# Channel sums in two fp32r passes, and another order of loads, copies and stores

## Chip, core and metric

One core of a Trainium2 chip runs the whole program. The metric is the device time of one execution in microseconds (us). The kernel before took 2388.77 us, the median of three runs (2387.86 to 2395.18).

## What is computed

The reference, cut to what matters. x is 16 images of 768 channels by 32x32 positions, all in float32:

```python
# layer 0
h = to_rows(gn(x)) @ W1.T + b1                    # gn: 32 groups, over group and space
h = gelu(layernorm(h, g1, beta1))                 # over the 768 channels, eps 1e-6
h = gelu(layernorm(h @ W2.T + b2, g2, beta2))
x = x + from_rows(h @ W3.T + b3)
# layer 1
g = gn(x)
x = x + g * hardsigmoid(g.mean((2, 3)) @ LW.T + Lb)[:, :, None, None]
```

## The kernel before

**Jobs and roles.** An image is held as 128 partitions x 6 channel planes x 1024 positions, the positions in two tiles of 512. Eight pairs of images (a, b) go through six jobs each, 48 jobs in all; job n has role n % 6. Roles 0 and 1 multiply images a and b by W1, roles 2 and 3 by W2, roles 4 and 5 by W3. W1 and W2 are done by a Strassen-like scheme in 7 steps (fast jobs), W3 in 8 plain steps. A step is 27 products of 128x128 by 128x512: for each of 3 contraction planes (c = 0, 1, 2) and each of 3 output planes there are three fp32r passes, high weights by high input, low weights by high input, high weights by low input (lines 655, 657, 658). Below, (r, k) is step k of a job of role r.

**Operands.** `high` (L725, ScalarE) rounds an input block to fp32r in `a_hi`; `low` (L1016, VectorE) forms the rest in `a_lo`. `t_sum` (L1042, VectorE) makes the input sums of the scheme. `copy_out` (L702, ScalarE) and `add` (L1051, VectorE) take products out of PSUM and free their banks.

**The layer norm of job n is finished during job n + 1.** The weights are centred, so only the sum of squares over channels is needed. `square` (L715, ScalarE) squares a block of three planes, `square_sum` (L1065, VectorE) adds three planes at a time into `sqsum`, and `ln_sum` (L569, TensorE) sums `sqsum` over the 128 partitions: one fp32 product with a column of ones per position tile, so two for each of the 32 fast jobs. `small_at` says where they stand in TensorE's order: tile 0 ahead of plane 2 of step 2, tile 1 ahead of plane 1 of step 3 of job n + 1. Then `ln_var` (L733, ScalarE) reads the sum, SyncE moves it (`turn_var` L438), GpSimd takes the power, SyncE stores it to DRAM (`store_rstd` L443) and reads it back over all partitions (`spread_rstd` L451), VectorE multiplies (`normalise` L1076), ScalarE applies gelu (L741).

**Order.** There is no scheduler: each engine's order is written out by hand in `job_fast` and `job_plain`, step by step, and each waits on semaphores in that order. SyncE's is the loop at the end of its block. It issues nearly all loads: a weight chunk of 1152 KB per step into one of four slots (`load_chunk` L418, three steps ahead), the images (`load_x` L382), rows of LW for the gate (`load_lw` L474), means (`spread_means` L455, L460). Before the load of image b of the next pair `load_x` waits until an earlier image's output is stored. ScalarE scales finished image parts by the gate (`excite` L757) and issues their stores (`send` L764). VectorE computes the gate (`squeeze` L1168, `gate` L1175 to L1184); for image b of the pair before this falls into roles 0 and 1. Output space is reused: `t_sum(n, 2)` in role 2 waits for the first half of such a store, `copy_out(n, 1)` in role 2 for the second.

## Time and profile before

| | |
|---|---|
| median of three runs | 2388.77 us |
| profiled execution, own time | 2390.72 us |
| its span, first to last instruction | 2389.0 us |
| mean granted TensorE clock | 0.985 |
| busy: TensorE / VectorE / ScalarE / GpSimd | 96 / 78 / 58 / 5 % |
| DMA, mean over the span | 233 GB/s |

Busy shares are means over stages with different limits; a matmul's end is modelled, so consecutive matmuls overlap in the records and what a stretch costs is read from their starts. An idle time of an engine is shown together with what ended it.

### The profile page before, as it was taken

What the parts mean: (1) busy time and instruction counts of PE and PEld (TensorE: products, weight loads), DVE (VectorE), ACT (ScalarE), POOL (GpSimd) and SP (SyncE); (2) the same over time, 40 slices, a digit from 0 to 9 for tenths busy, and PEclk for the clock granted to TensorE, in tenths of its full rate; (3) what the DMA queues carried; (4) which work ended last, traced back from release to release, by engine and by line L of the source; (5) the groups of instructions that cost most, each with busy time, mean ns of one, the idle gap of its engine ahead of it and who ended that gap; (6) DMA issues with size and microseconds to landing.
All of it is one profiled execution on the core that took longest, in us unless ns stands there. A gap on an engine that the chain in (4) does not pass through costs nothing.

```text
span 2389.0 us, 26311 instructions
## 1 busy us (share of the span) xinstructions
PE 2289.3 (96%) x9876; PEld 1826.0 (76%) x9876; DVE 1852.1 (78%) x2209; ACT 1374.2 (58%) x1480; POOL 108.7 (5%) x108
## 2 busy tenths in 40 slices
PE   5889999999999999999999999999999999999995
PEld 4667787777877777777887678777787777877784
DVE  7878688886887868786878868788688786878755
ACT  4666535773367724776357653576535773368621
POOL 0000000000000000000000000000000000000000
PEclk8999999999999999999999999999999999999997
DMA  6687757767576757675586565856757776567642
GB/s 234 222 299 244 262 190 287 227 239 254 195 261 226 259 191 258 237 265 205 193 306 255 183 220 197 337 195 218 261 193 286 242 240 238 207 249 255 249 148 106
DMA packets 174990, 557.55 MB, mean 233 GB/s; under 512 B 32400, under 2 KB 40848, under 8 KB 141584
## 3 DMA queue, kind: packets, MB, share of 16 engines
q1 hardware_dynamic: 149168, 507.60, 60.2%
q10 hardware_dynamic: 25696, 48.26, 5.6%
q8 instruction: 79, 1.29, 0.2%
q14 instruction: 47, 0.39, 0.1%
HBM read 483.94 MB, written 71.74 MB: 233 GB/s over the span
## 4 chain that ended last, share of the span: by engine, by line
PE 53%; issue 19%; DVE 11%; DMA 10%; ACT 4%; POOL 1%; SPq 0%; ACTq 0%; DVEq 0%; POOLq 0%
PE products L655 17%; PE products L657 17%; PE products L658 17%; DMA wr<-w_dram 3%; DMA out<-grp 3%; PE small L569 2%; ACT grp L757 2%; DVE xstat L1107 1%; DVE a_lo L1016 1%; DVE grp L1042 1%; DVE grp L1090 1%; DMA r_dram<-scal 1%; DVE sq L1168 1%; DMA m_dram<-scal 1%; DMA m_all<-m_dram 1%
## 5 line engine op out<-in xcount | busy, mean ns | idle before, releaser
L655 PE MATMUL products<-a_hi,wr 128*128 128x512 f32 x3168 | 1254.8, 396 | 36.7 <-DMA wr<-w_dram 22.4
L657 PE MATMUL products<-a_hi,wr 128*128 128x512 f32 x3168 | 1239.6, 391 | 0.0
L658 PE MATMUL products<-a_lo,wr 128*128 128x512 f32 x3168 | 1237.8, 391 | 0.0
L655 PEld LDWEIGHTS products<-a_hi,wr 128*128 128x128 f32 x3168 | 598.5, 189 | 221.3 <-issue 72.8
L725 ACT ACTIVATE a_hi<-grp 128x1536 fp32r<-128x1536 f32 x288 | 427.2, 1486 | 516.4 <-PE products L658 269.1
L1016 DVE TENSOR_TENSOR a_lo<-grp,a_hi 128x1536 fp32r<-128x1536 f32 x288 | 504.9, 1753 | 279.1 <-ACT a_hi L725 271.7
L658 PEld LDWEIGHTS products<-a_lo,wr 128*128 128x128 f32 x3168 | 597.8, 189 | 126.5
L657 PEld LDWEIGHTS products<-a_hi,wr 128*128 128x128 f32 x3168 | 598.2, 189 | 118.9
L741 ACT ACTIVATE grp<-grp,vec 128x512 f32<-128x512 f32 x384 | 284.2, 806 | 98.0 <-DVE grp L1076 97.8
L702 ACT ACTIVATE grp<-products,vec 128x512 f32<-128x512 f32 x384 | 236.8, 678 | 25.4 <-DMA out<-grp 15.0
L1042 DVE TENSOR_TENSOR grp<-grp 128x1536 f32<-128x1536 f32 x128 | 224.2, 1752 | 30.5 <-DMA out<-grp 27.7
L1076 DVE TENSOR_TENSOR grp<-grp,bc 128x1536 f32<-128x1536 f32 x128 | 220.7, 1750 | 32.2 <-DMA bc<-r_dram 32.2
L715 ACT ACTIVATE sq<-grp 128x1536 f32<-128x1536 f32 x128 | 189.3, 1479 | 42.0 <-DVE grp L1051 41.7
L1051 DVE TENSOR_TENSOR grp<-products,grp 128x1536 f32<-128x1536 f32 x96 | 168.2, 1752 | 54.7 <-PE products L658 49.4
L1065 DVE TENSOR_TENSOR sqsum<-sqsum,sq 128x512 f32<-128x512 f32 x256 | 176.7, 690 | 8.3 <-DVEq L1071 1.7
L757 ACT ACTIVATE grp<-grp,scal 128x1024 f32<-128x1024 f32 x90 | 106.5, 1232 | 87.7 <-DVE scal L1184 85.2
L984 POOL TENSOR_TENSOR scal<-scal 128x4 f32<-128x4 f32 x64 | 89.0, 1390 | 1429.4 <-DMA scal<-bc 1429.4
L1090 DVE SCALAR_TENSOR_TENSOR grp<-products,vec,grp 128x512 f32<-128x512 f32 x192 | 131.5, 739 | 21.0 <-PE products L658 21.0
L733 ACT ACTIVATE bc<-small,scal 1x512 f32<-1x512 f32 x64 | 43.0, 672 | 174.6 <-PE small L569 171.8
L1099 DVE BATCH_NORM_STATS2 ystat<-grp 128x6 f32<-128x512 f32 x192 | 119.6, 678 | 0.0
L749 ACT ACTIVATE grp<-grp,scal 128x1536 f32<-128x1536 f32 x61 | 98.7, 1664 | 9.3 <-DVE scal L1153 9.3
L1116 DVE BATCH_NORM_STATS2 xstat<-grp 128x6 f32<-128x512 f32 x108 | 66.2, 675 | 12.2 <-DMA grp<-in_x 12.2
(101 smaller groups left out, 547.7 us busy)
## 6 DMA issues: line engine op xcount, KB each, us to landing
wr<-w_dram SPq DMA_DIRECT2D x249, 1152.0 KB, 8.2
grp<-in_x SPq DMA_DIRECT2D x64, 768.0 KB, 12.8
grp<-in_x SPq DMA_DIRECT2D x32, 1536.0 KB, 13.5
out<-grp ACTq DMA_DIRECT2D x60, 768.0 KB, 10.2
xs<-in_x SPq DMA_DIRECT2D x42, 512.0 KB, 5.7
bc<-r_dram SPq DMA_DIRECT2D x64, 256.0 KB, 5.1
xs<-in_L_conv_W SPq DMA_DIRECT2D x35, 384.0 KB, 14.3
sq<-in_L_conv_W SPq DMA_DIRECT2D x32, 384.0 KB, 12.8
```

Source lines behind the costliest of these rows:

```text
L655: nc.tensor.matmul(acc, hi, a_hi[:, a, c, :], start=(fresh and c == 0), stop=False, skip_group_check=True)
L657: nc.tensor.matmul(acc, lo, a_hi[:, a, c, :], start=False, stop=False, skip_group_check=True)
L658: mm = nc.tensor.matmul(acc, hi, a_lo[:, a, c, :], start=False, stop=(c == HALF - 1), skip_group_check=True)
L702: nc.scalar.activation(dst[:, o, :], products[:, HALF * banks(n, k) + o, :], ACT.Identity, bias=bias[layer][:, c:c + 1], scale=1.0).then_i ...
L715: nc.scalar.activation(sq[:, no % 2], block(target(n), i), ACT.Square).then_inc(sq_ready, 1)
L725: nc.scalar.activation(a_hi[:, m % OPS], operand(n, j), ACT.Copy).then_inc(hi_ready, 1)
L741: g = nc.scalar.activation(t[:, o, :], t[:, o, :], ACT.Gelu, bias=bet[layer][:, c:c + 1], scale=gam[layer][:, c:c + 1])
L1016: nc.vector.tensor_tensor(a_lo[:, m % OPS], operand(n, j), a_hi[:, m % OPS].bitcast(F32), ALU.subtract) \
L1042: nc.vector.tensor_tensor(*args, ALU.subtract).then_inc(t_made, 1)
L1051: nc.vector.tensor_tensor(t, products[:, HALF * g:HALF * (g + 1), :], t, ALU.add).then_inc(add_ready, 1)
L1065: op = nc.vector.tensor_tensor(total, a, b, ALU.add)
L1076: nc.vector.tensor_tensor(t, t, bc[:, tile, :].unsqueeze(1).to_broadcast([P, HALF, TOK]), ALU.mult) \
```

## The change

**The channel sum.** `ln_sum` no longer multiplies `sqsum` in fp32. ScalarE rounds it to fp32r (`ln_high`, new), VectorE subtracts that from it (`ln_low`, new), and TensorE does two fp32r passes into the same PSUM row. There is one buffer for each part. For tile 0 the pair stands one plane earlier than the old sum. `ln_high` stands behind `square(n - 1, 3)` and `high(n, 3)` on ScalarE, `ln_low` ahead of `t_sum(n, 3)` and of `add(n, 0)` on VectorE. `square_sum` loses its wait for an earlier sum.

**SyncE.** From pair 1 on, in roles 1 to 3, the chunk of step 2 is issued ahead of `turn_var` and that of step 3 in step 4, between `store_rstd` and `spread_rstd` of tile 1. The load of image b moves from the end of role 5 to step 2 of role 0, behind that step's chunk.

**ScalarE.** Three of the gate's `excite` pieces in roles 1 and 2 each stand one place earlier, and so does the send behind them; the first plane of `copy_out(n, 2)` goes ahead of the first gelu of step 4.

```diff
@@ small_at
-        found += [(2, 2, ("ln0", n - 1)), (3, 1, ("ln1", n - 1))]
+        found += [(2, 1, ("ln0", n - 1)), (3, 1, ("ln1", n - 1))]
@@ SyncE
                         if k == 2:
+                            if fast(n) and q > 0:
+                                load_chunk(chunk_at(n, 2) + LEAD)
                             turn_var(n - 1, 0)
...
                             store_rstd(n - 1, 1)
+                            if fast(n) and q > 0:
+                                load_chunk(chunk_at(n, 3) + LEAD)
                             spread_rstd(n - 1, 1)
...
-                    if fast(n):
+                    if fast(n) and not (q > 0 and r > 0 and k in (2, 3)):
...
-                    if (r, k) == (5, 8) and nxt:
-                        load_x(2 * q + 3)
+                    if (r, k) == (0, 2) and q > 0:
+                        load_x(2 * q + 1)
@@ TensorE, ln_sum
-                pe.wait_ge(sq_used, 4 * fasts(n) + tile + 3)
-                nc.tensor.matmul(small[0:1, :], ones[:, 0:1], sqsum[:, tile, :], start=True, stop=True).then_inc(ln_made, 1)
+                pe.wait_ge(ss_high, 2 * fasts(n) + tile + 1)
+                nc.tensor.matmul(small[0:1, :], ones_r[:], ss_hi[:], start=True, stop=False)
+                pe.wait_ge(ss_low, 2 * fasts(n) + tile + 1)
+                nc.tensor.matmul(small[0:1, :], ones_r[:], ss_lo[:], start=False, stop=True).then_inc(ln_made, 1)
@@ ScalarE
+            def ln_high(n, tile):
+                act.wait_ge(sq_used, 4 * fasts(n) + tile + 3)
+                wait(act, ln_made, 2 * fasts(n) + tile)
+                nc.scalar.activation(ss_hi[:], sqsum[:, tile, :], ACT.Copy).then_inc(ss_high, 1)
...
                         if r == 2 and q > 0:
-                            excite(2 * q - 1, 3, 4)
+                            excite(2 * q - 1, 4, 5)
                         high(n, 2)
                         if late:
                             square(n - 1, 3)
+                            ln_high(n - 1, 0)
...
                         if r == 2 and q > 0:
-                            excite(2 * q - 1, 4, 5)
+                            excite(2 * q - 1, 5, 6)
+                            send(2 * q - 1, 1)
                         high(n, 3)
                         if late:
+                            ln_high(n - 1, 1)
                             ln_var(n - 1, 0)
-                        if r == 2 and q > 0:
-                            excite(2 * q - 1, 5, 6)
-                            send(2 * q - 1, 1)
...
                             high(n, 6)
+                            copy_out(n, 2, range(1))
                             gelu(n - 1, 0)
...
                         square(n, 2)
+                        if r == 1 and q > 0:
+                            excite(2 * q - 1, 3, 4)
@@ VectorE
+            def ln_low(n, tile):
+                dve.wait_ge(ss_high, 2 * fasts(n) + tile + 1)
+                wait(dve, ln_made, 2 * fasts(n) + tile)
+                nc.vector.tensor_tensor(ss_lo[:], sqsum[:, tile, :], ss_hi[:].bitcast(F32), ALU.subtract) \
+                    .then_inc(ss_low, 1)
...
                     if k == 2:
+                        if late:
+                            ln_low(n - 1, 0)
                         t_sum(n, 3)
...
                     if k == 3:
+                        if late:
+                            ln_low(n - 1, 1)
                         if r == 0:
                             gn_var(1, prev)
                         add(n, 0)
```

TensorE at step 3 of a fast job, around the sum of tile 1: the last products of plane 0, the sum, the first products of plane 1. Before:

```order
L655 MATMUL products<-a_hi,wr 128x512 [waits e_ready]
L657 MATMUL products<-a_hi,wr 128x512
L658 MATMUL products<-a_lo,wr 128x512
L569 MATMUL small<-sqsum,ones 1x512 [waits sq_used,ln_read]
L655 MATMUL products<-a_hi,wr 128x512
```

After:

```order
L666 MATMUL products<-a_hi,wr 128x512 [waits e_ready]
L668 MATMUL products<-a_hi,wr 128x512
L669 MATMUL products<-a_lo,wr 128x512
L578 MATMUL small<-ss_hi,ones_r 1x512 [waits ss_high,ln_read]
L580 MATMUL small<-ss_lo,ones_r 1x512 [waits ss_low]
L666 MATMUL products<-a_hi,wr 128x512
```

One fp32 product that waited for VectorE's running sum became two products, the first behind ScalarE's rounding and the second behind VectorE's subtraction.

VectorE in steps 1 and 2 of role 1, from the input sum of step 1 to that of step 2. Before (L1042 `t_sum`, L1065 `square_sum`, L1016 `low`, L1168 the last row of `squeeze`):

```order
L1042 TENSOR_TENSOR grp<-grp 128x1536 [waits t_made,prepped]
L1065 TENSOR_TENSOR sqsum<-sqsum,sq 128x512 [waits sq_step,sq_ready]
L1065 TENSOR_TENSOR sqsum<-sqsum,sq 128x512 [waits sq_step] x2
L1016 TENSOR_TENSOR a_lo<-grp,a_hi 128x1536 [waits sq_used,hi_ready]
L1168 SCALAR_TENSOR_TENSOR xs,scal<-xs,m_all 128x768 [waits lw_loaded5]
L1042 TENSOR_TENSOR grp<-grp 128x1536 [waits t_made]
```

After (L1065, L1086, L1039, L1196, in the same order, and L1098 `ln_low`):

```order
L1065 TENSOR_TENSOR grp<-grp 128x1536 [waits t_made,prepped]
L1086 TENSOR_TENSOR sqsum<-sqsum,sq 128x512 [waits sq_step,sq_ready]
L1086 TENSOR_TENSOR sqsum<-sqsum,sq 128x512 [waits sq_step] x2
L1039 TENSOR_TENSOR a_lo<-grp,a_hi 128x1536 [waits sq_used,hi_ready]
L1196 SCALAR_TENSOR_TENSOR xs,scal<-xs,m_all 128x768 [waits lw_loaded5]
L1098 TENSOR_TENSOR ss_lo<-sqsum,ss_hi 128x512 [waits ln_made,ss_high]
L1065 TENSOR_TENSOR grp<-grp 128x1536 [waits t_made]
```

The low part of tile 0 stands behind the whole work of step 1, the gate's row among it.

SyncE from the end of role 5 into role 0. Before (L418 weight chunk, L400 image for statistics, L382 image b, L474 rows of LW):

```order
L418 DMA wr<-w_dram 128x2304 [waits p_done]
L400 DMA xs<-in_x 128x1024 [waits xstat_ready]
L418 DMA wr<-w_dram 128x2304 [waits p_done]
L382 DMA grp<-in_x 128x3x512 [waits stored1,stored0]
L382 DMA grp<-in_x 128x3x512 x3
L418 DMA wr<-w_dram 128x2304 [waits p_done] x2
L474 DMA xs<-in_L_conv_W 128x768 [waits xstat_ready]
```

After (L423, L405, L387, L479):

```order
L423 DMA wr<-w_dram 128x2304 [waits p_done]
L405 DMA xs<-in_x 128x1024 [waits xstat_ready]
L423 DMA wr<-w_dram 128x2304 [waits p_done] x3
L387 DMA grp<-in_x 128x3x512 [waits stored1,stored0]
L387 DMA grp<-in_x 128x3x512 x3
L479 DMA xs<-in_L_conv_W 128x768 [waits xstat_ready]
```

Image b, with its wait for stored output, moved behind the chunks of steps 1 and 2 of role 0.

SyncE in steps 2 to 5 of role 1. Before (L438 `turn_var`, L443 `store_rstd`, L451 `spread_rstd`):

```order
L438 DMA scal<-bc 128x1x4 [waits ln_read]
L418 DMA wr<-w_dram 128x2304 [waits p_done]
L443 DMA r_dram<-scal 128x4 [waits rstd_ready]
L438 DMA scal<-bc 128x1x4 [waits ln_read]
L451 DMA bc<-r_dram 128x512 [waits z_ready,norm_ready,r_stored0]
L418 DMA wr<-w_dram 128x2304 [waits p_done]
L443 DMA r_dram<-scal 128x4 [waits rstd_ready]
L451 DMA bc<-r_dram 128x512 [waits z_ready,norm_ready,r_stored1]
L418 DMA wr<-w_dram 128x2304 [waits p_done] x5
```

After:

```order
L423 DMA wr<-w_dram 128x2304 [waits p_done] x3
L443 DMA scal<-bc 128x1x4 [waits ln_read]
L448 DMA r_dram<-scal 128x4 [waits rstd_ready]
L443 DMA scal<-bc 128x1x4 [waits ln_read]
L456 DMA bc<-r_dram 128x512 [waits z_ready,norm_ready,r_stored0]
L448 DMA r_dram<-scal 128x4 [waits rstd_ready]
L423 DMA wr<-w_dram 128x2304 [waits p_done]
L456 DMA bc<-r_dram 128x512 [waits z_ready,norm_ready,r_stored1]
L423 DMA wr<-w_dram 128x2304 [waits p_done] x6
```

The two chunks left their places between the small moves: one went ahead of all of them, the other behind the last small store.

## Rows read from the trace of the kernel before

**Rows 1.** TensorE's waits, 230 to 2330 us; us in total, times, longest.

```profile
PE products L655 <- DMA wr<-w_dram: 14.2, 10, 2.2
PE products L655 <- ACT grp L702: 8.6, 7, 1.6
PE small L569 <- DVE sqsum L1065: 3.0, 2, 2.0
```

**Rows 2.** Busy time by stretch; first value after POOL is the granted clock.

```profile
379.20:382.60 3.40, 3.40 (x10) 2.63 (x9) 3.15 (x4) 3.27 (x5) 0.00 (x0) 0.50 0.99 402
...
2096.10:2099.50 3.40, 3.40 (x10) 2.64 (x9) 2.66 (x3) 3.40 (x5) 0.00 (x0) 0.50 1.02 407
```

**Rows 3.** Timeline of TensorE, job 13, step 3: start us, us, instruction, count.

```profile
703.14 0.39 PE L658 MATMUL products<-a_lo,wr 128*128 128x512 f32 x1
...
703.82 0.39 PE L658 MATMUL products<-a_lo,wr 128*128 128x512 f32 x1
704.14 1.02 PE L569 MATMUL small<-sqsum,ones 128*1 128x512 f32 x2
...
705.66 0.39 PE L658 MATMUL products<-a_lo,wr 128*128 128x512 f32 x1
```

**Rows 4.** Timeline of SyncE's queue, job 24 (role 0), step 2.

```profile
1222.23 2.36 SPq L382 DMA_DIRECT2D grp<-in_x  x4
1224.63 1.12 SPq L418 DMA_DIRECT2D wr<-w_dram  x2
```

**Rows 5.** Timeline of SyncE's queue, job 19 (role 1), steps 4 and 5.

```profile
998.66 0.70 SPq L418 DMA_DIRECT2D wr<-w_dram  x1
1000.68 0.32 SPq L443 DMA_DIRECT2D r_dram<-scal  x1
1006.75 0.32 SPq L451 DMA_DIRECT2D bc<-r_dram  x1
```

**Rows 6.** VectorE's waits over the whole span.

```profile
DVE grp L1042 <- DMA out<-grp: 27.7, 7, 7.4
```

**Rows 7.** ScalarE's waits over the whole span.

```profile
ACT grp L702 <- DMA out<-grp: 15.0, 7, 2.7
```

**Rows 8.** Timeline, job 19, steps 1 and 2; 985.83 is the first product of plane 1.

```profile
982.61 2.14 DVE L1065 TENSOR_TENSOR sqsum<-sqsum,sq 128x512 f32<-128x512 f32 x3
...
984.13 1.47 ACT L715 ACTIVATE sq<-grp 128x1536 f32<-128x1536 f32 x1
...
984.90 1.76 DVE L1016 TENSOR_TENSOR a_lo<-grp,a_hi 128x1536 fp32r<-128x1536 f32 x1
...
985.83 0.39 PE L655 MATMUL products<-a_hi,wr 128*128 128x512 f32 x1
...
986.57 0.95 DVE L1168 SCALAR_TENSOR_TENSOR xs<-xs,m_all 128x768 f32<-128x768 f32 x1
...
987.45 1.75 DVE L1042 TENSOR_TENSOR grp<-grp 128x1536 f32<-128x1536 f32 x1
```

**Rows 9.** The same place in jobs 7 and 43, the first and last of seven.

```profile
413.23 0.39 PE L655 MATMUL products<-a_hi,wr 128*128 128x512 f32 x1
...
414.06 1.75 DVE L1042 TENSOR_TENSOR grp<-grp 128x1536 f32<-128x1536 f32 x1
...
2130.07 0.39 PE L655 MATMUL products<-a_hi,wr 128*128 128x512 f32 x1
...
2130.90 1.75 DVE L1042 TENSOR_TENSOR grp<-grp 128x1536 f32<-128x1536 f32 x1
```

**Rows 10.** Timeline, job 20 (role 2), steps 1 and 2.

```profile
1026.74 1.76 DVE L1042 TENSOR_TENSOR grp<-grp 128x1536 f32<-128x1536 f32 x1 [2.76 <-DMA out<-grp]
...
1031.02 0.39 PE L655 MATMUL products<-a_hi,wr 128*128 128x512 f32 x1
```

**Rows 11.** Timeline, job 21 (role 3), step 2.

```profile
1077.22 1.75 DVE L1042 TENSOR_TENSOR grp<-grp 128x1536 f32<-128x1536 f32 x1
...
1077.50 0.39 PE L655 MATMUL products<-a_hi,wr 128*128 128x512 f32 x1
```

More of the change, by code:

```diff
@@ L191, in program @@
         sqsum = sb("sqsum", [P, TILES, TOK])
+        ss_hi = sb("ss_hi", [P, TOK], F32R)
+        ss_lo = sb("ss_lo", [P, TOK], F32R)
+        ones_r = sb("ones_r", [P, 1], F32R)
         bc = sb("bc", [P, TILES, TOK])
@@ L309, in program @@
         b_read = sem("b_read")
+        ss_high = sem("ss_high")
+        ss_low = sem("ss_low")
         ln_made = sem("ln_made")
@@ L689, in _, with copy_out @@
         def _(act):
-            def copy_out(n, which):
+            def copy_out(n, which, planes=range(HALF)):
                 layer = role(n) // 2
@@ L698, in copy_out @@
                     act.wait_ge(stored[which], 32 * (2 * (n // 6)))
-                for o in range(HALF):
+                for o in planes:
                     act.wait_ge(p_done, done(n, k) - 2 + o)
@@ L865, in job_fast @@
                     if k == 5:
-                        copy_out(n, 2)
+                        copy_out(n, 2, range(1 if late else 0, HALF))
                         if late:
@@ L908, in job_plain @@
                             square(n - 1, 3)
+                            ln_high(n - 1, 0)
                     if r == 4 and k in (2, 3):
+                        if k == 2:
+                            ln_high(n - 1, 1)
                         ln_var(n - 1, k - 2)
@@ L1057, in square_sum @@
                 dve.wait_ge(sq_ready, 4 * fasts(n) + no + 1)
-                if first:
-                    wait(dve, ln_made, 2 * fasts(n) + tile - 1)
                 part = sq[:, no % 2]
@@ L1382, in job_plain @@
                         if r == 4:
+                            ln_low(n - 1, 0)
                             square_sum(n - 1, 3)
@@ L1389, in job_plain @@
                     if k == 3:
-                        if r == 5:
+                        if r == 4:
+                            ln_low(n - 1, 1)
+                        else:
                             gn_var(1, im)
@@ L1466, in _ @@
             low(0, 0)
+            nc.vector.tensor_copy(ones_r[:], ones[:, 0:1])
             low_w1(1)
```

## The prediction

> **What bounds the kernel now.** I first read TensorE's waits between 230 and 2330 us, that is without the start, where weights are turned, and without the end [rows 1]. In 2100 us TensorE waits only 25.8 us: 14.2 for weight chunks (ten times), 8.6 for ScalarE's `copy_out` (seven times), 3.0 for the running sums of squares (twice). So the time is the sum of what TensorE does, and an edit counts in two ways: it makes TensorE's stream shorter, or it makes or removes one of its waits. The second view is the granted clock of the stretches behind the chunk waits [rows 2]: three times after 230 us (the first and the last stand there) the clock stands at 0.50, the lower of its two levels, 1.2 GHz, for 3.4 us behind a wait of about 2 us. Ten products ran there; at the full rate it would be 15. The third view is the timeline of the other engines around the places where the new waits stand [rows 4 to 11].
>
> **The sum itself.** In an undisturbed stream a product follows the last after 0.227 us (703.14 to 703.82 is three of them) [rows 3]. From 703.82, before a channel sum, to 705.66, the third product behind it, 1.84 us pass, where three products take 0.68: one fp32 sum costs 1.16 us, 5.1 times an ordinary product. Its successor is two fp32r passes of the same 512 columns, whose price no row shows. From below it is two ordinary products, 0.45 us. From above, what the old sum pays over four products (1.16 - 0.91 = 0.25, for changing weights and kind) comes on top once: 0.70. I take 0.51, near the lower end, since the neighbours are fp32r too and their weights are loaded beside running products; so 0.65 us is saved per sum (0.46 to 0.71). There are two sums in each of four jobs of each of eight pairs, 64. In the first pair the path runs through the making of W2 and W3 on VectorE and SyncE, which get no shorter, so I count that pair as nothing (0 to 5 us). The other 56 give 56 x 0.65 = **36.4 us** (25.8 to 39.8).
>
> A page bears on the price. The rows say that an fp32 sum costs 5.1 ordinary products. The Trainium skill, "FP8 and Floating Point Precision", section TensorE Precision Notes, says that true FP32 takes 4 passes through the array. By that rule alone two of four passes go, 0.45 us each time, and the 56 sums would give 25.4 us, 11 less than by my value; no run here has yet shown an fp32r sum of this shape.
>
> **SyncE: image b and the chunks.** The load of image b waited at SyncE until 1222.23 for a stored output, and the chunks of steps 1 and 2 of role 0 stood behind it, issued at 1224.63 [rows 4]. The first of them is used three steps after its place, and TensorE waited for it at step 4 of role 0 in each of seven pairs; the half-clock stretches follow these waits. Now both chunks go first, as soon as their slots are free, the first some 8 us earlier (estimate: a step of 27 x 0.227 = 6.1 us and the 2.36 us of issuing image b), and image b is behind them. The wait goes. In roles 1 to 3 a chunk no longer stands ahead of the small moves of the layer norm: at 998.66 a chunk was issued, at 1000.68 the 2 KB store behind it, and its landing let the next instruction go only at 1006.75 [rows 5]. Now that store goes ahead of the chunk; `spread_rstd` and the chunks behind it come about 3 us earlier (estimate: the chunk's share of the 6.1 us). The chunk of step 3 moves later by about 2 us, to 1001 in this job, and is needed two steps on, near 1010: hidden, and the wait would be back if the store it now stands behind came 5 us later.
>
> **ScalarE.** The remaining chunk waits and the waits for `copy_out` lie in role 2, where `copy_out(n, 1)` waits for the second half of a store, 15.0 us in seven pairs [rows 7], and `copy_out(n, 2)` stands behind the first gelu. The send goes ahead of one `excite` piece and two other instructions, about 3 us sooner, against 2.7 us of longest wait; and the plane of `copy_out(n, 2)` that TensorE needs first goes ahead of the gelu. Behind the moved pieces stand as many instructions as before. I take all 25.8 us as gone, and the three slow stretches with 5 x 0.227 = 1.1 us each: **29.1 us**. From below I keep 20, if a third of the waits stays.
>
> **What the new parts cost.** `ln_high` is a third of the columns of the square ahead of it (1.47 us), `ln_low` has the shape of one running sum (2.14 / 3 = 0.71 us) [rows 8]. 64 of each are some 45 us of VectorE and 40 of ScalarE, beside TensorE's work unless TensorE waits. Where does it? In role 1, VectorE is busy without a gap: sums at 982.61, `low` at 984.90, the gate's row at 986.57, free at 987.45 [rows 8]. The square ends at 985.60, so the high part is there near 986.3. `ln_low` then ends near 988.2. TensorE comes to plane 1 at 985.83, does the high pass and stands from 986.06: a wait of 2.1 us where there was none. The start of the next VectorE work against plane 1 is +0.83, 1.61, 1.62, 2.03, 1.09, 2.04 and +0.83 us in the seven pairs (the first and last in [rows 9]), 1.44 in the mean; with 0.71 for the low part and less 0.23 for the high pass that is 1.9 us a pair. For tile 1 VectorE has 1.67 + 2.29 + 1.67 + 0.71 us and the gate's six small instructions between the two low parts, more than 6.3 us, against 27 products and two passes on TensorE, 6.6: 0 to 1 us more, I take 0.5. Queued behind `ln_low` are `t_sum(n, 3)` and `add(n, 0)`; TensorE waits for them through `low` and a bank two steps later, too far to be felt. Role 1: 7 x 2.4 = **16.8 us**.
>
> In role 2 VectorE's `t_sum(n, 2)` waits for the first half of a store, 27.7 us in seven pairs [rows 6], 2.76 of them in job 20 [rows 10]. Without it the chain 1.75 + 2.14 + 1.76 from 1023.98 ends at 1029.6, `ln_low` at 1030.3, ahead of plane 1 (1031.02). The store shares the DMA engines with the chunks; as these come some 3 us earlier in role 1, they are through earlier and I take the wait as gone: 0. In role 3 VectorE is free 0.28 us before plane 1 [rows 11]: 0.71 - 0.28 - 0.23 = 0.2 us, a little under **2 us** in seven pairs. In role 4 the sums end ahead of step 2; nothing. New waits of about 2 us can bring the half clock, as 3 of 7 did: for seven of them I take two stretches, **2.2 us**. Dropping the wait in `square_sum` frees nothing: no row has it late.
>
> **Sum.** 36.4 + 29.1 - 16.8 - 2 - 2.2 = 44.5 us, on an execution with a span of 2389.0 and 2390.72 us in all, 1.95 above the median of the three runs. A difference carries over: 2388.77 - 44.5 = **2344 us**.
>
> **Rivals.**
> *The stores stay late (15%).* If the first half of the store still lands as late, each of the seven pairs has 27.7 / 7 = 4.0 us of wait less the 0.9 us of room in job 20: 3.0 x 7 = 21 us and another slow stretch, 2366. For it: all chunks are still moved, only earlier.
> A page speaks for it. The waits on that store differ from pair to pair, up to 7.4 us [rows 6], though it is the same size each time. The Trainium skill, "DMA: Bandwidth & Descriptors", section Queues, rings and completion order, says that each DMA engine takes turns between its queues, packet by packet; then the store has its turn whatever SyncE has queued, and an earlier chunk would not help it. By that rule, this rival.
> *VectorE catches up (12%).* The gap that VectorE leaves ahead of the gate's rows closes, the low part of role 1 is there in time, and 16.8 + 2.2 us aren't paid: 2325.
> *The pair is no cheaper (7%).* If two fp32r passes with one column of weights cost what the fp32 sum does, the change doesn't do what it says at TensorE: 36.4 us less, 2381.
> *Slower (6%).* The one mechanism is the store in role 2. Gains are 65.5 us; role 1, role 3 and half clocks behind all 14 long waits (15.4) take 34.2. The rest is eaten from 31.3 / 7 = 4.5 us of stall a pair, a store wait of 5.4 us; at the longest seen, 7.4 in every pair, it is 7 x 6.5 = 45.5: 2403.
>
> **How the numbers follow.** Forecast 60% at 2344; by its own bounds (sum 25.8 to 44.8 with the first pair, waits 20 to 29.1, new waits 10 to 29) from 2325 to 2372. The range for 8 in 10 takes in the first two rivals and leaves out the last two and the ends: 2322 to 2370. A measurement of this kernel tells about 0.3% (7.2 us) from no change: faster 0.87 (forecast and two rivals), same 0.07 (the pair no cheaper, on the edge), slower 0.06.
>
> **What would show it.** After the change: around a channel sum three products and the pair in 1.1 to 1.4 us; no chunk wait in step 4 of role 0; in role 1 TensorE waiting about 2 us for the low part in step 2, none in role 4; no store wait at `t_sum` in role 2. I am wrong if the pair's spacing is 1 us or more, if the waits in role 2 stay, or if VectorE, late in role 1, hands its lateness on to the steps behind.

## The result, and the profile after

The changed kernel takes 2350.36 us in the median (2348.28 to 2353.81, four runs), the kernel before 2388.32 on the same chip: a ratio of 0.984, with an interval from 0.981 to 0.986. The forecast was 2344 in a range of 2322 to 2370. The profiled execution of the changed kernel took 2351.68 us with a span of 2349.9. Where a row below names a line, L666 to L669 are the products, L578 and L580 the two passes of the sum, L742 `ln_high`, L1098 `ln_low`, L1065 `t_sum`, L713 `copy_out`.

Of all waits between 230 and 2330 us, longest sum first, these are the rows of TensorE that answer to [rows 1] and one of VectorE, of the kernel after (line, what it waited for, us in total, times, longest). TensorE's rows left out belong to the end of the program:

```profile
PE small L580 <- DVE ss_lo L1098: 18.0, 19, 1.6
...
PE small L578 <- ACT ss_hi L742: 2.8, 5, 0.7
...
DVE grp L1104 <- DMA bc<-r_dram: 0.6, 1, 0.6
PE small L578 <- ACT bc L750: 0.5, 1, 0.5
```

Neither the chunks nor `copy_out` are left among them; the sum itself has taken their place. VectorE's and ScalarE's waits for the store [rows 6, 7] are gone too, as the page's list of groups shows: what stands behind the second bar is the idle time ahead of the group, 4.3 us each, and none of it is a DMA.

```profile
L713 ACT ACTIVATE grp<-products,vec 128x512 f32<-128x512 f32 x384 | 238.0, 678 | 4.3 <-PE products L669 4.2
L1065 DVE TENSOR_TENSOR grp<-grp 128x1536 f32<-128x1536 f32 x128 | 224.3, 1752 | 4.3 <-DVE sqsum L1086 3.2
```

Four places on the timeline of the kernel after (start us, us, engine, line; in brackets the idle time before it and what ended it). First a sum of tile 1 that waits for nothing, job 15, which answers to [rows 3]; then role 1 of job 19, which answers to [rows 8]; then role 2 of job 14; then job 1, in the first pair.

```profile
794.14 0.39 PE L669 MATMUL products<-a_lo,wr 128*128 128x512 f32 x1
794.36 0.40 PE L578 MATMUL small<-ss_hi,ones_r 128*1 128x512 f32 x1
794.60 0.40 PE L580 MATMUL small<-ss_lo,ones_r 128*1 128x512 f32 x1
794.83 0.39 PE L666 MATMUL products<-a_hi,wr 128*128 128x512 f32 x1
...
974.92 1.76 DVE L1039 TENSOR_TENSOR a_lo<-grp,a_hi 128x1536 fp32r<-128x1536 f32 x1
...
975.52 0.61 ACT L742 ACTIVATE ss_hi<-sqsum 128x512 fp32r<-128x512 f32 x1
...
976.27 0.39 PE L578 MATMUL small<-ss_hi,ones_r 128*1 128x512 f32 x1 [0.68 <-ACT ss_hi L742]
976.60 0.95 DVE L1196 SCALAR_TENSOR_TENSOR xs<-xs,m_all 128x768 f32<-128x768 f32 x1
...
977.47 0.69 DVE L1098 TENSOR_TENSOR ss_lo<-sqsum,ss_hi 128x512 fp32r<-128x512 f32 x1
...
978.22 0.43 PE L580 MATMUL small<-ss_lo,ones_r 128*1 128x512 f32 x1 [1.56 <-DVE ss_lo L1098]
978.44 0.63 PE L666 MATMUL products<-a_hi,wr 128*128 128x512 f32 x1
978.87 0.63 PE L668 MATMUL products<-a_hi,wr 128*128 128x512 f32 x1
...
744.43 2.30 ACTq L781 DMA_DIRECT2D out<-grp  x2
...
746.83 1.49 ACT L736 ACTIVATE a_hi<-grp 128x1536 fp32r<-128x1536 f32 x1 [2.43 <-PE products L669]
...
748.23 0.61 ACT L742 ACTIVATE ss_hi<-sqsum 128x512 fp32r<-128x512 f32 x1
748.35 1.76 DVE L1039 TENSOR_TENSOR a_lo<-grp,a_hi 128x1536 fp32r<-128x1536 f32 x1 [1.94 <-ACT a_hi L736]
...
750.03 0.69 DVE L1098 TENSOR_TENSOR ss_lo<-sqsum,ss_hi 128x512 fp32r<-128x512 f32 x1
...
750.77 0.39 PE L580 MATMUL small<-ss_lo,ones_r 128*1 128x512 f32 x1 [0.60 <-DVE ss_lo L1098]
...
101.35 1.50 DVE L1274 TENSOR_TENSOR xs<-grp,xs 128x384 fp32r<-128x384 f32 x3 [0.65 <-ACT xs L822]
102.76 0.68 DVE L1098 TENSOR_TENSOR ss_lo<-sqsum,ss_hi 128x512 fp32r<-128x512 f32 x1
```

From 794.14 to 794.83, 0.69 us, one product and the pair pass; a product takes 0.227, so the pair adds 0.46. In job 19 the high part is late by 0.68 us and the low part, behind VectorE's row for the gate, by another 1.56; the products behind it start 0.43 us apart instead of 0.227. That is the lower level of the clock, 1.2 GHz, as the stretch shows (the first value after POOL is the granted clock; the stretch takes in a little of what follows, so 0.52 and not 0.50), and it answers to [rows 2]:

```profile
978.60:982.00 3.40, 3.40 (x10) 2.63 (x9) 3.21 (x4) 1.57 (x2) 0.00 (x0) 0.52 0.00 0
```

In job 14 ScalarE issues the moved store at 744.43; this holds it for 2.30 us, `high(n, 3)` starts only then, and the high and low parts of tile 1 come late behind it. (The row of `high(n, 3)` puts its idle time down to a product, but the last one that it had to wait for, in step 1, had started at 740.9.) In job 1 the low part stands behind the making of W2, and TensorE stands still for 4.2 us, 3.3 of them for the low part.

The lengths of the jobs, from the start of each job's first product to that of the next, say where the time went. Sums over pairs 1 to 7, us (the two columns to the right are experiments, told below):

| | before | after | order alone | pair only in roles 2 to 4 |
|---|---|---|---|---|
| role 0 | 325.8 | 307.2 | 306.8 | 307.1 |
| role 1 | 316.4 | 329.3 | 316.4 | 316.4 |
| role 2 | 335.0 | 312.9 | 316.3 | 313.3 |
| role 3 | 316.3 | 306.9 | 316.3 | 306.9 |
| role 4 | 359.1 | 349.7 | 359.1 | 349.7 |
| role 5, with the end | 379.2 | 379.7 | 379.0 | 379.8 |
| all of pair 0 | 323.8 | 330.8 | 327.9 | 325.5 |

Pairs 1 to 7 became 46.2 us shorter and pair 0 became 7.0 longer, 6.3 of it in job 1. (Job 0, which has no channel sum, took 55.0 to 58.1 us in the kernels of this document, so a us or two of pair 0 says nothing.) A fast job with two sums and no wait takes 45.19 us with the old sum and 43.84 with the pair (role 3), so each of its two sums costs 0.68 less. By that floor role 1 could stand at 306.9; it stands 22.4 above it.

### The profile page after: what moved, and what is told of

Same layout as the page of the kernel before. It is cut to its first block, busy times and chain, and to the rows that moved or that the text cites. A ratio compares the mean times of both kernels' runs of the same rounds, so it can differ in the third digit from the quotient of the medians.

```text
span 2349.9 us, 26566 instructions
## 1 busy us (share of the span) xinstructions
PE 2248.3 (96%) x9876; PEld 1838.3 (78%) x9876; DVE 1891.5 (80%) x2274; ACT 1405.6 (60%) x1544; POOL 111.2 (5%) x108
## 4 chain that ended last, share of the span: by engine, by line
PE 60%; DVE 20%; issue 8%; ACT 5%; DMA 5%; ACTq 1%; SPq 0%; DVEq 0%; POOL 0%; POOLq 0%
PE products L666 20%; PE products L669 20%; PE products L668 19%; DVE grp L1065 4%; DVE a_lo L1039 3%; DVE sqsum L1086 2%; DMA m_dram<-scal 2%; ACT a_hi L736 1%; DVE grp L1074 1%; ACT grp L713 1%; DVE xs L1196 1%; DMA wr<-w_dram 1%; DMA m_all<-m_dram 1%; DVE grp L1104 1%; DVE grp L1118 1%
## 5 line engine op out<-in xcount | busy, mean ns | idle before, releaser
L666 PE MATMUL products<-a_hi,wr 128*128 128x512 f32 x3168 | 1247.0, 394 | 14.6 <-DMA wr<-w_dram 8.1
L669 PE MATMUL products<-a_lo,wr 128*128 128x512 f32 x3168 | 1240.0, 391 | 0.0
L666 PEld LDWEIGHTS products<-a_hi,wr 128*128 128x128 f32 x3168 | 599.3, 189 | 143.0 <-issue 13.1
L669 PEld LDWEIGHTS products<-a_lo,wr 128*128 128x128 f32 x3168 | 598.6, 189 | 126.0
L1039 DVE TENSOR_TENSOR a_lo<-grp,a_hi 128x1536 fp32r<-128x1536 f32 x288 | 505.1, 1754 | 238.1 <-ACT a_hi L736 231.8
L713 ACT ACTIVATE grp<-products,vec 128x512 f32<-128x512 f32 x384 | 238.0, 678 | 4.3 <-PE products L669 4.2
L1065 DVE TENSOR_TENSOR grp<-grp 128x1536 f32<-128x1536 f32 x128 | 224.3, 1752 | 4.3 <-DVE sqsum L1086 3.2
L1086 DVE TENSOR_TENSOR sqsum<-sqsum,sq 128x512 f32<-128x512 f32 x256 | 176.9, 691 | 8.3 <-DVEq L1092 1.7
```

Source lines behind the costliest of these rows:

```text
L666: nc.tensor.matmul(acc, hi, a_hi[:, a, c, :], start=(fresh and c == 0), stop=False, skip_group_check=True)
L669: mm = nc.tensor.matmul(acc, hi, a_lo[:, a, c, :], start=False, stop=(c == HALF - 1), skip_group_check=True)
L713: nc.scalar.activation(dst[:, o, :], products[:, HALF * banks(n, k) + o, :], ACT.Identity, bias=bias[layer][:, c:c + 1], scale=1.0).then_i ...
L1039: nc.vector.tensor_tensor(a_lo[:, m % OPS], operand(n, j), a_hi[:, m % OPS].bitcast(F32), ALU.subtract) \
L1065: nc.vector.tensor_tensor(*args, ALU.subtract).then_inc(t_made, 1)
L1086: op = nc.vector.tensor_tensor(total, a, b, ALU.add)
```

## The experiments

The first four runs split the change into its parts; what each theory expected of them stands with each. They led to the theory that the later runs test: the order brings the gain, and what the cheaper sum saves is given back in waits for its two parts, because ScalarE and VectorE have no room for them in roles 1 and 2 and in job 1. Its rival is that each of these waits has a cause of its own and can be taken away alone. All runs in one table; ratios are to the kernel before on the same chip, whose median was 2388 to 2394 us.

| kernel | median us | ratio | interval |
|---|---|---|---|
| after | 2350.36 | 0.984 | 0.981 to 0.986 |
| e1, sum alone | 2408.74 | 1.007 | 1.005 to 1.009 |
| e2, order alone | 2355.94 | 0.985 | 0.983 to 0.987 |
| e3, SyncE's order alone | 2355.28 | 0.985 | 0.983 to 0.986 |
| e4, ScalarE's order alone | 2382.20 | 0.996 | 0.994 to 0.997 |
| e12, image b's load alone | 2381.66 | 0.996 | 0.994 to 0.998 |
| e5, job 0 with the old sum | 2351.55 | 0.983 | 0.981 to 0.985 |
| e6, sums of role 1 later | 2343.69 | 0.980 | 0.978 to 0.982 |
| e7, send of role 2 later | 2355.17 | 0.984 | 0.982 to 0.986 |
| e8, e5 to e7 together | 2345.38 | 0.980 | 0.978 to 0.982 |
| e9, pair only in roles 2 to 4 | 2334.09 | 0.976 | 0.974 to 0.977 |
| e10, and second sum of role 2 later | 2332.25 | 0.974 | 0.973 to 0.976 |
| e11, no low part | 2318.80 | 0.970 | 0.968 to 0.972 |

### The two halves of the change apart

The sum alone (e1) is the changed kernel with the hunks of SyncE and ScalarE's order taken back:

```diff
@@ SyncE
-                            if fast(n) and q > 0:
-                                load_chunk(chunk_at(n, 2) + LEAD)
...
-                    if (r, k) == (0, 2) and q > 0:
-                        load_x(2 * q + 1)
+                    if (r, k) == (5, 8) and nxt:
+                        load_x(2 * q + 3)
@@ ScalarE
-                            excite(2 * q - 1, 4, 5)
+                            excite(2 * q - 1, 3, 4)
```

> The kernel before with the two-pass channel sum alone; loads, copies, scaling and stores in the old order. Theory A (the sum saves 64 x 0.68 = 44 us of TensorE, but its low part depends on VectorE being on time, which the old order does not give): waits for the low part of about 10 us in the first pair, 7 x 2.8 in role 1, 7 x 3.0 in role 2 behind the store wait of VectorE (27.7 us before), 2 in role 3, some 50 us in all, so within 10 us of the kernel before: 2380 to 2398. Theory B (sum and order add up, each alone worth what the changed kernel shows of it): 44 less 22 of waits as in the changed kernel: 2364 to 2370.

The order alone (e2) has those hunks and none of the sum's:

```diff
@@ ln_sum
+                pe.wait_ge(sq_used, 4 * fasts(n) + tile + 3)
+                nc.tensor.matmul(small[0:1, :], ones[:, 0:1], sqsum[:, tile, :], start=True, stop=True).then_inc(ln_made, 1)
-                pe.wait_ge(ss_high, 2 * fasts(n) + tile + 1)
-                nc.tensor.matmul(small[0:1, :], ones_r[:], ss_hi[:], start=True, stop=False)
...
```

> The kernel before with the new order of chunk, image, copy and scaling alone; the channel sum stays one fp32 product. Theory A and B alike: the 25.8 us of waits of TensorE and the 3.3 us of half clock behind them go, and the fp32 sums cost 1.16 us each as before: 2356 to 2363. A third theory (the old waits only move): above 2375.

The sum alone makes the kernel slower, by 0.5 to 0.9%, 15.7 us in the medians, which is more than either theory had; the order alone is as fast as both within the intervals. The waits of e1, 230 to 2330 us, all engines:

```profile
DVE grp L1060 <- DMA out<-grp: 29.2, 7, 6.7
PE products L662 <- DMA wr<-w_dram: 20.8, 14, 2.5
PE small L574 <- ACT ss_hi L738: 19.7, 10, 4.8
PE small L576 <- DVE ss_lo L1093: 16.5, 20, 1.5
...
PE products L662 <- ACT grp L709: 6.6, 7, 1.6
```

VectorE waits 29.2 us for the store in role 2, as before [rows 6]; the sum now stands a plane earlier and needs one more step of ScalarE and VectorE behind that wait, so the wait reaches TensorE. By the lengths of the jobs role 2 takes 348.1 us over pairs 1 to 7, 41 above its floor of 306.9, with 23 of them ahead of the sum of tile 0, and role 1 329.2, as after the change. This is the mechanism of the prediction's slower rival, in the kernel that lacks the new order. With the new order and the old sum, e2 has no TensorE wait at all in the stretch that belongs to these jobs.

### Which part of the order

SyncE's hunks alone (e3), on the kernel before:

```diff
+                            if fast(n) and q > 0:
+                                load_chunk(chunk_at(n, 2) + LEAD)
                             turn_var(n - 1, 0)
...
+                    if (r, k) == (0, 2) and q > 0:
+                        load_x(2 * q + 1)
```

> Of the new order only what SyncE issues (chunks of steps 2 and 3, image b). Theory A: chunk waits in role 0 and the half clock go, some 15 us, and VectorE's wait for the store in role 2 falls from 27.7 us to under 8, because the chunks are through earlier; ScalarE's copy in role 2 still waits for the second half of the store, part of TensorE's 8.6 us stays: 2365 to 2374. Rival (the store has its turn whatever SyncE has queued): the 27.7 us stay above 20, same 2370 to 2376.

ScalarE's hunks alone (e4):

```diff
+                            copy_out(n, 2, range(1))
                             gelu(n - 1, 0)
...
+                            excite(2 * q - 1, 5, 6)
+                            send(2 * q - 1, 1)
                         high(n, 3)
```

> Of the new order only what ScalarE does (gate pieces and send earlier, one plane of the copy ahead of the gelu). Theory A: TensorE's 8.6 us of waits for the copy go, the 14.2 us of chunk waits and VectorE's 27.7 us for the first half of the store stay: 2376 to 2382. Rival (the store wait at VectorE comes from ScalarE's order): the 27.7 us fall below 10 here and not with SyncE's order alone.

And of SyncE's part the load of image b alone (e12):

```diff
-                    if (r, k) == (5, 8) and nxt:
-                        load_x(2 * q + 3)
+                    if (r, k) == (0, 2) and q > 0:
+                        load_x(2 * q + 1)
```

> The kernel before with one edit: the load of the next image's input x moved from step 8 of role 5 to step 2 of role 0, behind the two chunks of steps 1 and 2. The order of the chunks in roles 1 to 3, ScalarE's order and the sum are as before. Theory A: this edit alone removes the waits of role 0 (13.7 us in pairs 1 to 7, 3.6 of the half clock, some 1.5 beside) and the chunk order alone removes those of role 2: role 0 falls from 325.8 to 307 us over pairs 1 to 7, role 2 stays at 335: 19 us less than before, 2374 (2371 to 2377). Rival B: the moved load, 2.4 us of issuing and its transfer, makes the chunks and the stores of roles 1 and 2 later still, and part is given back there: 2380 to 2390. Rival C: the stores of role 2 were late because of what the wait in role 0 had pushed behind it, and both go with this edit: 2353 to 2360.

SyncE's order alone gives the whole gain; its time lies 10 us below the range that I had expected. The same view of e3, in which the rows of TensorE belong to the end of the program:

```profile
PE turn L585 <- DVE scal L1137: 3.7, 1, 3.7
DVE grp L1046 <- DMA out<-grp: 3.7, 3, 2.0
PE turn L585 <- DVE scal L1147: 0.7, 1, 0.7
```

Of e4:

```profile
DVE grp L1043 <- DMA out<-grp: 28.5, 7, 6.9
...
PE products L655 <- DMA wr<-w_dram: 10.8, 8, 2.1
```

Of e12:

```profile
DVE grp L1042 <- DMA out<-grp: 35.6, 7, 7.5
DVE grp L1076 <- DMA bc<-r_dram: 34.4, 16, 5.0
ACT grp L702 <- DMA out<-grp: 13.6, 6, 3.4
PE products L655 <- ACT grp L702: 9.4, 8, 1.9
PE small L569 <- DVE sqsum L1065: 7.3, 4, 2.4
PE products L655 <- DMA wr<-w_dram: 2.3, 3, 1.1
```

The moved load of image b removes the waits of role 0: over pairs 1 to 7 it falls from 325.8 to 306.9 us, as theory A had it. In role 2 the store comes later instead (35.6 against 27.7 us of VectorE's wait), and role 2 grows from 335.0 to 342.4: rival B for the rest. The chunks of roles 1 to 3, which are all that e3 has beside it, remove that: 35.6 falls to 3.7. (The chunks' order without the moved load was not run; its share is the difference of e3 and e12.) ScalarE's earlier sends alone take away ScalarE's own store wait, but not VectorE's and not the chunk waits.

### Where the saved time of the sum went

Job 0's two sums as one fp32 pass again (e5), with `square_sum`'s wait for an earlier sum back where its row is summed that way:

```diff
+def split(n):
+    return n >= 1
...
+                if not split(n):
+                    pe.wait_ge(sq_used, 4 * fasts(n) + tile + 3)
+                    nc.tensor.matmul(small[0:1, :], ones[:, 0:1], sqsum[:, tile, :], start=True, stop=True).then_inc(ln_made, 1)
+                    return
```

> The changed kernel with one thing taken back: the two channel sums of job 0, which stand in job 1, go the old way again, as one fp32 pass without high and low parts; the other 62 keep the pair. Job 1 took 69.26 us before and 75.59 after. Theory A: the new VectorE and ScalarE instructions of these two sums stand in the making of W2 there, which is what that job waits for, so the 6.3 us go: 2344 us (2341 to 2347) against 2350.4. Rival B: the 6.3 us come from elsewhere (the first loads, the moved plane of copy_out): 2350 to 2352. Rival C: as the prediction had it, the pair is a gain there too: 2352 or more.

Job 1 fell from 75.59 to 67.93 us and pair 0 from 330.8 to 325.7, as theory A said. The time did not follow: role 1 took 333.8 us over pairs 1 to 7 in this profile against 329.3. In five of the seven jobs, not two, the half clock came behind the wait for the low part, which is 3.4 of the 4.5 us. The edit changes nothing in these jobs; whether this differs between executions or is handed on from pair 0 is not shown. The runs of each kernel spread over 5.5 us, so by the time alone the 5 us of pair 0 are not told from nothing.

The sums of role 1 one plane later (e6), the send of role 2 in its old place (e7), and e5 to e7 together (e8):

```diff
@@ small_at, e6
+        at = 2 if r == 1 else 1
-        found += [(2, 1, ("ln0", n - 1)), (3, 1, ("ln1", n - 1))]
+        found += [(2, at, ("ln0", n - 1)), (3, at, ("ln1", n - 1))]
@@ ScalarE, e7
-                            send(2 * q - 1, 1)
                         high(n, 3)
                         if late:
                             ln_high(n - 1, 1)
                             ln_var(n - 1, 0)
+                        if r == 2 and q > 0:
+                            send(2 * q - 1, 1)
```

> The changed kernel with both channel sums placed one plane of nine products (2.0 us) later in TensorE's order, in role 1 only (step 2 and step 3, plane 2 in place of plane 1). After the change TensorE stood there 2.25 us (tile 0) and 0.51 us (tile 1) in the mean of seven pairs, 19.3 us, and twice 1.1 us at the half clock behind it. Theory A: VectorE is late with the low part by a fixed amount and nothing behind it is in a hurry, so all but 7 x 0.25 us goes: 2331 us (2327 to 2335) against 2350.4. Rival B: the later sum makes the variance, the small moves and the normalising late, so that a wait of the same size comes up a few steps on: 2340 to 2352.

> The changed kernel with the second half of the store sent from its old place on ScalarE, behind high(n, 3), ln_high(n - 1, 1) and ln_var(n - 1, 0) of role 2. After the change TensorE stood 0.87 us in the mean at tile 1 of role 2, which was not forecast. Theory A: issuing the two stores holds ScalarE for 2.3 us, the high and low parts of tile 1 come late by that, and the wait goes: 7 x 0.87 = 6.1 us, 2344 us (2342 to 2347). Rival B: the store now lands some 3 us later, copy_out(n, 1) waits for it again and TensorE for copy_out: 2349 to 2356. Rival C: the wait belongs to VectorE alone and stays: 2350.

> The three edits together on the changed kernel: the sums of job 0 as one fp32 pass, the sums of role 1 one plane later, the send of role 2 in its old place. Theory A: the three are independent and add up, 6.3 + 19 + 6.1 = 31: 2319 us (2315 to 2324). With no wait at any sum this is near the floor: every sum 0.68 us cheaper than in the kernel with the new order and the old sum (2355.9 us), 62 x 0.68 = 42 us, 2314 us. Rival B: they share one lateness of VectorE, and what one takes away the other has already given: 2325 to 2335.

None of the three gave what theory A said. The times of e6 and e7 lie in the ranges of their rivals B, and that of e8 lies 10 us above the ranges of both of its theories. The waits of e6, and ScalarE's issue of the moved send in its job 14:

```profile
DVE grp L1066 <- DMA out<-grp: 9.0, 5, 2.8
PE small L581 <- DVE ss_lo L1099: 8.6, 16, 0.9
PE products L667 <- ACT grp L714: 5.4, 7, 0.8
...
743.44 0.92 ACTq L782 DMA_DIRECT2D out<-grp  x2
```

and of e7:

```profile
PE small L580 <- DVE ss_lo L1099: 12.4, 10, 1.6
DVE grp L1105 <- DMA bc<-r_dram: 11.6, 10, 1.7
PE products L666 <- DMA wr<-w_dram: 5.2, 7, 1.2
```

In e6 role 1 falls from 329.3 to 320.6 us, not to 309. The wait for tile 0 is nearly gone, that for tile 1 stands at 0.7 us in every pair, and a new one of 0.93 us in every pair has come up at step 5, for `copy_out` on ScalarE. Three of the seven role 2 jobs wait 1.3 to 1.9 us for tile 0; in these VectorE waits 2.2 to 2.8 us for the store again. In e7 the wait for tile 1 of role 2 is gone, as theory A said, and in its place TensorE waits 0.8 to 1.4 us for a weight chunk at step 6 of role 2 in every pair, as long as the wait that went. So in e6, e7 and e8 a wait taken away at one place came back as one of the same kind of size a few steps on, but not from one cause: `copy_out` on ScalarE, the store and a weight chunk all take part. That ScalarE and VectorE have no slack for the two new instructions per sum is therefore not shown by these three.

For role 2 the traces show more. In e6 the send stands where it stands after the change. In its first four role 2 jobs of pairs 1 to 7 the two issues held ScalarE for 0.92 to 1.04 us, and tile 1 waits 0.14 us or less; in the other three they took 1.76 to 2.40 us, and tile 1 waits 0.76 to 1.14. After the change all seven took 2.22 to 3.25 us, and the waits are 0.67 to 1.71, the longest behind the longest issue. So the wait at tile 1 follows the time for which the issue holds ScalarE, and not the place alone. With the old sum, in e2, the two took 0.92 us in six of the seven jobs at the same place. Why they take longer in other kernels is open.

If VectorE and ScalarE have no room in role 1, the pair must go from there, not be moved (e9), and then the second sum of role 2 can go one plane later (e10):

```diff
@@ on e5
 def split(n):
-    return n >= 1
+    return role(n) > 0
...
@@ small_at, e10
-        found += [(2, 1 if split(n - 1) else 2, ("ln0", n - 1)), (3, 1, ("ln1", n - 1))]
+        found += [(2, 1 if split(n - 1) else 2, ("ln0", n - 1)), (3, 2 if r == 2 else 1, ("ln1", n - 1))]
```

> The changed kernel with the pair kept only for the sums that stand in roles 2, 3 and 4; the two that stand in role 1 of each pair (of job 0 among them) go the old way again as one fp32 pass, in their old place. Theory A: in role 1 VectorE has no room for the low part, and TensorE pays more for waiting than the pair saves; role 1 falls from 47.04 us in the mean of pairs 1 to 7 to the 45.19 that it takes with the old sum, 7 x 1.85 = 13.0, and job 1 gives 5 as when job 0 alone went back; role 2 stays as it is: 2332 us (2328 to 2336). Rival B: VectorE and ScalarE then also come earlier into role 2, and its 7 x 0.87 go as well: 2326 or less. Rival C: the waits move on into role 2, as part of them did when the sums of role 1 stood one plane later: 2340 or more.

> The same, and the second sum of role 2 one plane of nine products later. Theory A: its wait of 0.87 us a pair goes and nothing else is late: 6 us less than the kernel above, 2326 (2322 to 2330). Rival B: what hangs on the sum comes 2 us later, and a wait of nearly the same size comes up at a later step, as 0.93 us a pair did in role 1 when its sums stood later: within 2 us of the kernel above.

e9 came out as theory A said: role 1 takes 45.20 us in each of seven pairs, and 4.8 us of waits for the low part are left, all in role 2:

```profile
PE small L592 <- DVE ss_lo L1116: 4.8, 7, 0.9
```

That shows that the pair costs role 1 more than it saves there as the order stands. It does not show that no order has room: no run puts the low part ahead of the gate's row on VectorE. In job 19 after the change the high part ended at 976.13 and `low` at 976.68, so the low part could have begun about 0.8 us before 977.47 (an estimate from these rows).

In e10 six of the seven role 2 jobs stand at their floor of 43.84, the profiled span is 4.1 us shorter, and the median 1.8. The intervals of e9 and e10 overlap, so that step is shown by the trace and not by the time, which lies in the range of rival B; the later wait that B had came up in one job of the seven, 0.8 us at step 6. Both are faster than the changed kernel, whose interval theirs don't touch. e10 is the fastest kernel here that computes the whole sum.

Last, the low part left out (e11), with one pass over the rounded sums:

```diff
                 nc.tensor.matmul(small[0:1, :], ones_r[:], ss_hi[:], start=True, stop=True).then_inc(ln_made, 1)
-                pe.wait_ge(ss_low, 2 * fasts(n) + tile + 1)
-                nc.tensor.matmul(small[0:1, :], ones_r[:], ss_lo[:], start=False, stop=True).then_inc(ln_made, 1)
...
```

The subtraction on VectorE is left out with it, and `square_sum` waits for an earlier sum again, as it does before the change.

> The changed kernel with the low part left out: no subtraction on VectorE and one fp32r pass for each sum, over the high part alone, so that the sums of squares are those of rounded values. Theory A: it is the low part on VectorE that TensorE waits for. Its 25.4 us of waits in pairs 1 to 7 go, 8.7 in job 1, some 4 of the half clock, and 64 passes of 0.23 (14.5): 2298 us (2292 to 2306). Rival B: the high part on ScalarE is late as well, and the same waits come back at the first pass: 2315 to 2335.

```profile
DVE grp L1063 <- DMA out<-grp: 25.6, 7, 6.6
PE small L578 <- ACT ss_hi L740: 15.0, 12, 4.8
```

Its profiled execution took 2327.35 us, 8 more than its other three, so these waits are on the high side. Role 1 falls from 329.3 to 307.7 us over pairs 1 to 7, 4.4 above its floor (43.33 x 7): with the low part away, 3.9 us of waits at the sums are left there by the starts, where 19.3 stood after the change. So in role 1 it was the low part on VectorE for the most part, and the high part for 3.9 us at most. The time lies in the range of rival B, but not for B's reason alone. Role 2 takes 322.2, 9.3 more than after the change, since VectorE waits for the store again, 25.6 us, although SyncE's order is the new one. By the starts, `t_sum` began 16.9 to 21.4 us after the send, against 16.0 or less after the change, where it waited for nothing. Why the store lands later is not settled by these runs: a shorter role 1 alone does not do it, since in e9, with 45.20 us, VectorE does not wait for the store.

## Why the prediction was right, and where it was not

**The price of the pair: right.** Forecast 0.51 us, saving 0.65; measured 0.46 to 0.47, saving 0.68, and 56 of them are 38 us. The rule of the Trainium skill, "FP8 and Floating Point Precision", section TensorE Precision Notes, that true FP32 takes 4 passes, would have given a saving of 0.45 each. As a price of the sum the trace does not bear it out: the fp32 sum cost 5.1 products [rows 3], the pair 2.1.

**The old waits: right in kind, too small in size.** I took 25.8 us from [rows 1] and 3.3 for the half clock, 29.1. Order alone removes 19.0 in role 0 and 18.7 in role 2, 37.7 in all. The sum of the waits leaves out what is lost around them: in role 0 the starts show 13.2 us of waits (12.1 in the list), 4.9 in slower products behind three of them, 1.6 each where I had 1.1, and 0.9 in small gaps. The right size stood in the trace of before: roles 1 and 3 took 45.19 us, role 2 the same work in 47.9.

**SyncE and ScalarE: the result right, the share not.** I put the loss of the waits in role 2 down to both. SyncE's order is enough; with the old sum ScalarE's adds nothing to it. With the pair it is worth about what it costs: e7 shows 0.9 us a pair in the mean at step 6 without the earlier send, and after the change it is 0.87 at the sum with it.

**New waits in role 1: right.** 2.4 us a pair forecast (1.9 and 0.5), 2.25 and 0.51 measured, from the chain that I had read on VectorE; in job 19 2.1 forecast, 0.68 + 1.56 measured. I took two half-clock stretches of 1.1 us, and there were two, of 1.7. With them role 1 lost 22.4 us against its floor, where I had 19.0.

**Role 2: wrong.** I had 0 and it was 6.0, 0.87 a pair at tile 1. The step that failed is the sentence that behind the moved pieces stand as many instructions as before. It counted instructions and not what each holds: the send ahead of `high(n, 3)` held ScalarE's queue for 2.2 to 3.3 us in each of the seven jobs (2.30 in job 14), and in e6, where it held it for 0.92, the wait was not there. For tile 0 the step held; the store's wait is gone.

**Roles 3 and 4:** 2 us forecast for role 3, none measured; none in role 4, as forecast.

**The first pair: wrong in sign.** I took 0, or a gain of 5; it took 7.0 longer, 6.3 of it in job 1. I had argued that its path runs through VectorE's making of W2, and not drawn from it that a low part queued behind that work makes TensorE wait there, 4.2 us at tile 0 alone. Taking only job 0's pair back gave 5.1 us of the pair's length.

In sum: 44.5 forecast for pairs 1 to 7, and 46.2 measured, because 8.6 more from old waits, 1.7 more from the pair and 2 from role 3 stand against 6.0 of role 2 and 3.4 of role 1 (the rest, 1.2, is in roles 0 and 5 and in rounding); the first pair then took 7.0 more, so that the profiled execution came out 5 above its forecast, and the median 6. The errors nearly cancelled, and that is luck: the old waits were off by 8.6 us, the first pair by 7.0 and role 2 by 6.0. What the prediction did not say is that the cheap sum and the new order don't add: the sum alone is a loss of 0.7%, and on top of the order it can't be told from nothing.

**The rivals.** The stores did not stay late after the change, so that rival fell. I had drawn it from the rule of the Trainium skill, "DMA: Bandwidth & Descriptors", section Queues, rings and completion order, that each DMA engine takes turns between its queues, packet by packet. No run here shows these turns. What I drew from the rule, that an earlier chunk would not help the store, is mine and not the page's, and it was wrong: moving SyncE's chunks alone took VectorE's wait for the store from 35.6 (e12) to 3.7 us (e3), with ScalarE's sends in their old places. e11 shows that the order of the chunks is not all that sets it. VectorE did not catch up in role 1, the pair was cheaper, and the slower mechanism showed in e1 alone.

## What to carry to other kernels

Price a wait by the length of the job that has it against a twin that has none, rather than by the sum of the waits in the list. Before a cheaper form of an operation on the bound engine is paid for with work on two others, look at each place where it stands for the room these have there, and keep the old form where they have none: here the pair is worth 0.68 us a sum in roles 3 and 4, and in role 2 where its second sum stands a plane later (e10), and it costs more than it saves in role 1. When an instruction is moved ahead of another on a queue, count how long it holds the queue, a DMA issue too.

## What was not expected of the hardware

Issuing two stores from ScalarE's queue took 2.30 us at one place (744.43, above), during which no activation began; the 60 such issues of the kernel after took 0.38 to 2.84 us each, 0.46 in the median. The same two issues at the same place took 0.92 us in six of seven jobs of e2, and 2.2 to 3.3 in all seven after the change; why is open. A wait of one length did not always bring the half clock: in role 1 after the change waits at tile 0 of 2.31 and 2.55 us did, and 2.32, 2.43 and 2.49 us did not. And the landing of a store of unchanged size moved by up to 5 us with the order in which another queue's loads were issued: from the send to the start of `t_sum` it was 17.7 to 22.6 us in e12 and 15.5 to 17.6 in e3, which differ in the chunks' order alone (18.2 to 23.1 before the change, 16.0 or less after). It moved back in part in e11 (16.9 to 21.4), where SyncE's order is that of the changed kernel; why is open.
